# Expert weights loaded straight into their low halves, six halves asked for at once, all input tiles resident

**Profiler page.** One profiled execution on the slowest core, in us unless ns is written; L12 is line 12 of the kernel. 1 busy time (PEld: TensorE's weight loads), 2 busy tenths in 40 slices (PEclk: granted clock), 3 DMA queues, 4 the chain that ended last, 5 costly groups with the idle time before them and its releaser, 6 DMA issues.

```text
span 357.9 us, 5578 instructions
## 1 busy us (share of the span) xinstructions
PE 312.8 (87%) x1629; PEld 223.1 (62%) x1629; DVE 238.3 (67%) x557; ACT 170.6 (48%) x295; POOL 210.1 (59%) x227
## 2 busy tenths in 40 slices
PE   2786793587999999999999989589999999999964
PEld 1586793475888888888888767245556555553412
DVE  3878868861444344757678895998787978883313
ACT  1878881111333333333233224457777667586740
POOL 3386999746567676775656722885688887000000
PEclk9999887555999999999999999789999999999996
DMA  7999992405354555654344411469998999410113
GB/s 225 313 404 395 321 275 93 208 5 172 98 167 159 165 176 158 196 187 157 131 152 145 117 59 60 120 173 182 317 234 159 229 178 141 114 39 0 60 59 117
DMA packets 31003, 59.59 MB, mean 167 GB/s; under 512 B 5504, under 2 KB 5632, under 8 KB 30848
## 3 DMA queue, kind: packets, MB, share of 16 engines
q1 hardware_dynamic: 20864, 39.59, 31.4%
q0 software_dynamic: 7728, 18.62, 24.8%
q10 hardware_dynamic: 2384, 1.04, 1.1%
HBM read 38.52 MB, written 18.61 MB: 160 GB/s over the span
## 4 chain that ended last, share of the span: by engine, by line
PE 78%; DVE 11%; issue 4%; ACT 4%; DMA 2%; POOL 0%; SPq 0%; DVEq 0%; POOLq 0%; ACTq 0%
PE ps_s L1118 31%; PE ps_t L1050 10%; PE ps_o L1065 8%; PE ps_s L979 7%; PE ps_s L1039 7%; PE ps_t L1098 5%; PE ps_t L965 2%; PE ps_m L1010 2%; DVE hot_row L819 1%; DMA row_in<-in_L_attn_x_dram 1%; ACT probs L654 1%; PE ps_m L1022 1%; PE ps_m L1014 1%; DVE v_ones L890 1%; PE ps_o L1039 1%
## 5 line engine op out<-in xcount | busy, mean ns | idle before, releaser
L1118 PE MATMUL ps_s<-w_split,t_hi 128*128 x312 | 101.7, 407 | 2.2 <-issue 1.9
L654 ACT ACTIVATE probs<-ps_t 128x512 f32<-128x512 f32 x128 | 69.7, 596 | 31.7 <-PE ps_t L1050 30.1
L845 DVE TENSOR_REDUCE row_max<-ps_s 128x1 f32<-128x512 f32 x112 | 72.0, 683 | 12.5 <-PE ps_s L1039 12.0
L493 POOL TENSOR_TENSOR row_mid<-row_mid,bias_o 128x512 f32<-128x512 f32 x39 | 50.6, 1297 | 47.4 <-ACT row_mid L599 47.4
L599 ACT ACTIVATE row_mid<-row_mid 128x512 f32<-128x512 f32 x39 | 24.7, 632 | 94.7 <-DVE row_mid L866 94.7
L1118 PEld LDWEIGHTS ps_s<-w_split,t_hi 128*128 128x128 f32 x312 | 56.7, 192 | 13.7 <-issue 3.3
L1118 PE MATMUL ps_s<-w_split,t_lo 128*128 x156 | 61.9, 397 | 0.0
L1050 PE MATMUL ps_t<-q_t,k_head 128*128 128x512 f32 x128 | 57.0, 457 | 3.1 <-ACT probs L654 2.7
L519 POOL DMA_INDIRECT acc<-expert_rows,slots_i x32 | 49.7, 1552 | 14.5 <-issue 8.7
L1050 PEld LDWEIGHTS ps_t<-q_t,k_head 128*128 128x128 f32 x128 | 23.9, 191 | 43.7 <-ACT probs L654 31.4
L866 DVE TENSOR_TENSOR row_mid<-ps_s,bias_e 128x512 f32<-128x512 f32 x39 | 27.0, 692 | 32.1 <-PE ps_s L1118 30.9
(11 more groups left out here) (134 smaller groups left out, 431.1 us busy)
## 6 DMA issues: line engine op xcount, KB each, us to landing
expert_rows<-row_mid SPq DMA_DIRECT2D x39, 256.0 KB, 2.0
stage<-in_L_ffn_W_e_dram SPq DMA_DIRECT2D x16, 512.0 KB, 7.9
xn_rows<-row_mid SPq DMA_DIRECT2D x16, 256.0 KB, 6.2
acc<-in_L_attn_x_dram SPq DMA_DIRECT2D x16, 256.0 KB, 7.1
out_dram<-res SPq DMA_DIRECT2D x16, 256.0 KB, 2.0
row_in<-in_L_attn_x_dram SPq DMA_DIRECT2D x8, 256.0 KB, 6.2
w_split<-in_L_attn_x_dram SPq DMA_DIRECT2D x8, 256.0 KB, 8.6
bias_e<-in_L_ffn_b_e_dram SPq DMA_DIRECT2D x1, 2048.0 KB, 7.5
```

Of the source, the lines that this page charges most:

```text
L493: pool.tensor_tensor(row_mid[:, n % 4, :], row_mid[:, n % 4, :], bias_o[:], ALU.add).then_inc(y_done, 1)
L654: act.activation(probs[:, n % 2, j, :], ps_t[:, j % 2, :], ACT.Exp).then_inc(exp_done, 1)
L845: dve.tensor_reduce(row_max[:, b % 2, h, i:i + 1], score_bank(n), AX.X, ALU.max).then_inc(max_done, 1)
L1118: mm = pe.matmul(ps_s[:, n % 2, :], a[:, n % 2, ks], rhs, start=(k == 0), stop=(k == 3 * KC - 1))
```

**Old kernel.**

| | before |
|---|---|
| median of 3 runs | 362.17 us (360.97 to 363.67) |
| the profiled execution | 359.6 us, span 357.9 us |
| PE busy | 312.8 us (87%) |
| DVE busy | 238.3 us (67%) |
| POOL busy | 210.1 us (59%) |
| ACT busy | 170.6 us (48%) |
| DMA moved | 59.59 MB, mean 167 GB/s |

**Reference program.**

```python
xn = layernorm(x)                               # x: 4 x 512 x 512, f32, no scale or shift
qk = (xn @ Wqk.T + bqk).reshape(b, n, 8, 8, 2)  # 8 heads of 8
attn = softmax(q @ k.T) / 8                     # per head, 512 x 512
a = (attn @ v) @ Wo.T + bo
top = top_k(xn @ W_gate + b_gate, 2)            # 8 experts
y = mean over the two of relu(xn @ W_e[e] + b_e[e])   # W_e: 8 x 512 x 512
out = x + a + y
```

**Patch.** The ring of five stages is gone. A raw half is loaded into the place of its low half; ScalarE reads it there to make the high half, and GpSimd subtracts in place. The memory of the stages holds the input tiles 6 to 15, so that no input tile shares a buffer. Six weight halves are issued from ScalarE's queue at the start; SyncE issues the others, half i + 6 after the store of tile i, with no wait on GpSimd. The loads of `wo` and `bias_o` move from ScalarE's queue to SyncE's, behind the first store. ScalarE splits half 0 at tile 1, halves 1 and 2 at tile 2, then half i at tile i. The two semaphores per tile of the final accumulation become one.

```diff
-        stage = sb("stage", [P, RW, 2, F], F32, sub)
+        x_far = sb("x_far", [P, NT - RI, D], F32, sub)
...
+        def load_w(queue, c):
+            e, half = divmod(c, 2)
+            src = we[e].rearrange("(c p) h -> p c h", p=P)[:, 2 * half:2 * half + 2, :]
+            queue.dma_start(w_half(c, 1).bitcast(F32), src).then_inc(w_in[c], 16)
...
-            for i in range(RI):
+            for i in range(XF):
                 load_x(i)
-            load_w(0)
-            load_x(RI)
-            load_w(1)
-            load_x(RI + 1)
...
                 sp.wait_ge(xn_made, i + 1)
                 sp.dma_start(xn_dram[i * P:(i + 1) * P, :], row_mid[:, i % 4, :]).then_inc(xn_out[i % 4], 16)
-                if i + RI + 2 < NT:
-                    load_x(i + RI + 2)
-                if i + 2 < NT:
-                    load_w(i + 2)
+                if i == 0:
+                    sp.dma_start(wo_dst[:, :, 0:HD], wo_src).then_inc(wo_in, 16)
+                    sp.dma_start(wo_dst[:, :, HD:2 * HD], wo_src).then_inc(wo_in, 16)
+                    sp.dma_start(bias_o[:], bo.rearrange("(a d) -> a d", a=1).to_broadcast([P, D])).then_inc(bias_o_in, 16)
+                if i + XF < NT:
+                    load_x(i + XF)
+                if i + WF < 2 * NE:
+                    load_w(sp, i + WF)
...
-                pool.wait_ge(w_in[c % RW], 16 * (c // RW + 1))
+                pool.wait_ge(w_in[c], 16)
                 pool.wait_ge(w_hi_made, c + 1)
-                pool.tensor_tensor(w_split[:, e, 1, cs, :], stage[:, c % RW, :, :], w_split[:, e, 0, cs, :].bitcast(F32),
+                pool.tensor_tensor(w_half(c, 1), w_half(c, 1).bitcast(F32), w_half(c, 0).bitcast(F32),
                                    ALU.subtract).then_inc(w_lo_made, 1)
...
-            act.dma_start(wo_dst[:, :, 0:HD], wo_src).then_inc(wo_in, 16)
-            act.dma_start(wo_dst[:, :, HD:2 * HD], wo_src).then_inc(wo_in, 16)
-            act.dma_start(bias_o[:], row(bo)).then_inc(bias_o_in, 16)
+            for c in range(WF):
+                load_w(act, c)
...
-                if i >= 1:
-                    split_w(i - 1)
+                for c in {0: (), 1: (0,), 2: (1, 2)}.get(i, (i,)):
+                    split_w(c)
             hi(NT - 1)
-            split_w(NT - 1)
```

More of the change, by code:

```diff
@@ L32 @@
 RI = 6
-RW = 5
 RS = 3
 GROUPS = ((0, 2), (2, 4), (4, 8), (8, 12), (12, 16))
-RX = 14
+XF = 8
+WF = 6
 ROOT_AT = {1: 2, 4: 3, 8: 4}
@@ L180, in attention_and_experts @@
         weights_split = sem("weights_split")
-        x_in = [sem(f"x_in{s}") for s in range(RX)]
+        x_in = [sem(f"x_in{i}") for i in range(NT)]
         xn_out = [sem(f"xn_out{s}") for s in range(4)]
@@ L191, in attention_and_experts @@
         proj_kept = sem("proj_kept")
-        w_in = [sem(f"w_in{s}") for s in range(RW)]
+        w_in = [sem(f"w_in{c}") for c in range(2 * NE)]
         w_hi_made = sem("w_hi_made")
@@ L228, in attention_and_experts @@
         acc_in = [sem(f"acc_in{i}") for i in range(NT)]
-        ya_in = [sem(f"ya_in{i}") for i in range(NT)]
-        yb_in = [sem(f"yb_in{i}") for i in range(NT)]
+        y_in = [sem(f"y_in{i}") for i in range(NT)]
         y_relu = sem("y_relu")
@@ L292, in x_buf, with w_half @@
         def x_buf(i):
[L294 to L300, removed]
+            return row_in[:, i, :] if i < RI else x_far[:, i - RI, :]
+        def w_half(c, part):
+            e, half = divmod(c, 2)
+            return w_split[:, e, part, 2 * half:2 * half + 2, :]
+        def load_w(queue, c):
+            e, half = divmod(c, 2)
+            src = we[e].rearrange("(c p) h -> p c h", p=P)[:, 2 * half:2 * half + 2, :]
+            queue.dma_start(w_half(c, 1).bitcast(F32), src).then_inc(w_in[c], 16)
         def weight_buf(n):
@@ L330, in load_x @@
             def load_x(i):
[L331 to L342, removed]
-            for i in range(RI):
+                sp.dma_start(x_buf(i), x_rows[i * P:(i + 1) * P, :]).then_inc(x_in[i], 16)
+            for i in range(XF):
                 load_x(i)
-            load_w(0)
-            load_x(RI)
-            load_w(1)
-            load_x(RI + 1)
+            wo_src = wo.rearrange("(c p) k -> p c k", p=P)
+            wo_dst = weight_buf(2).rearrange("p (c k) -> p c k", c=KC)
             for i in range(NT):
@@ L353, in _ @@
                 sp.dma_start(xn_dram[i * P:(i + 1) * P, :], row_mid[:, i % 4, :]).then_inc(xn_out[i % 4], 16)
-                if i + RI + 2 < NT:
-                    load_x(i + RI + 2)
-                if i + 2 < NT:
-                    load_w(i + 2)
+                if i == 0:
[6 more added lines that the diff above has]
+                    load_w(sp, i + WF)
             sp.wait_ge(projected, NT)
             sp.wait_ge(proj_kept, NT)
-            sp.wait_ge(w_lo_made, 2 * NE)
-            sp.wait_ge(w_hi_made, 2 * NE)
             sp.dma_start(bias_e[:], be.rearrange("(a e) h -> a e h", a=1).to_broadcast([P, NE, F])).then_inc(bias_e_in, 16)
@@ L446, in _ @@
             for c in range(2 * NE):
-                e, half = divmod(c, 2)
                 if c in ROOT_AT:
                     root(ROOT_AT[c])
-                pool.wait_ge(w_in[c % RW], 16 * (c // RW + 1))
+                pool.wait_ge(w_in[c], 16)
                 pool.wait_ge(w_hi_made, c + 1)
-                cs = slice(2 * half, 2 * half + 2)
-                pool.tensor_tensor(w_split[:, e, 1, cs, :], stage[:, c % RW, :, :], w_split[:, e, 0, cs, :].bitcast(F32),
+                pool.tensor_tensor(w_half(c, 1), w_half(c, 1).bitcast(F32), w_half(c, 0).bitcast(F32),
                                    ALU.subtract).then_inc(w_lo_made, 1)
@@ L514, in _, with add_rows @@
                 pool.wait_ge(y_out[s], 16 * ((NS - s + 3) // 4))
-            def add_rows(i, r, before_it, landed):
-                pool.wait_ge(before_it[i], 16)
+            def add_rows(i, r, earlier):
+                pool.wait_ge(earlier[i], 16)
                 pool.indirect_dma_start(acc[:, i, :], None, y_dram,
                                         bass.IndirectOffsetOnAxis(ap=slots_i[:, r, i:i + 1], axis=0),
-                                        compute_op=ALU.add).then_inc(landed[i], 16)
+                                        compute_op=ALU.add).then_inc(y_in[i], 16)
             for i in range(NT + 2):
                 if i < NT:
-                    add_rows(i, 0, acc_in, ya_in)
+                    add_rows(i, 0, acc_in)
                 if i >= 2:
-                    add_rows(i - 2, 1, ya_in, yb_in)
+                    add_rows(i - 2, 1, y_in)
                 if i == NT // 2:
@@ L542, in _ @@
             act.dma_start(bias_p[:, 3 * HD:PW], row(bg)).then_inc(biases_in, 16)
-            wo_src = wo.rearrange("(c p) k -> p c k", p=P)
-            wo_dst = weight_buf(2).rearrange("p (c k) -> p c k", c=KC)
-            act.dma_start(wo_dst[:, :, 0:HD], wo_src).then_inc(wo_in, 16)
-            act.dma_start(wo_dst[:, :, HD:2 * HD], wo_src).then_inc(wo_in, 16)
-            act.dma_start(bias_o[:], row(bo)).then_inc(bias_o_in, 16)
+            for c in range(WF):
+                load_w(act, c)
             act.wait_ge(consts_ready, 2)
@@ L551, in split_w @@
             def split_w(c):
[L553 to L556, removed]
+                act.wait_ge(w_in[c], 16)
+                act.activation(w_half(c, 0), w_half(c, 1).bitcast(F32), ACT.Copy).then_inc(w_hi_made, 1)
             def hi(i):
@@ L566, in _ @@
                 act.wait_ge(norm_ready, 2 * (norm_group(i) + 1))
-                x_landed(act, i)
+                act.wait_ge(x_in[i], 16)
                 if i >= 4:
@@ L680, in moments @@
             def moments(i):
-                x_landed(dve, i)
+                dve.wait_ge(x_in[i], 16)
                 link(dve.bn_stats(stats[:, i % 4, :], x_buf(i)))
@@ L921, in result @@
                 m = misc_no[("out", b, i)]
-                dve.wait_ge(yb_in[n], 16)
+                dve.wait_ge(y_in[n], 32)
                 if n >= 4:
```

**Outcome.** New time over old: 1.0109, so slower.

| | before | after |
|---|---|---|
| median | 362.75 us (360.97 to 363.67, 4 runs) | 366.29 us (364.69 to 367.80, 4 runs) |
| ratio after / before | | 1.0109 (95%: 1.0064 to 1.0154) |
| profiled execution, span | 359.6, 357.9 us | 364.69, 362.9 us |
| ScalarE's first normalisation starts | 9.54 us | 11.55 us |
| third / fourth root on GpSimd starts | 30.38 / 41.23 us | 34.35 / 45.24 us |

The changed kernel is about 1.1% slower. The profiled execution of the kernel before, 359.6 us, is shorter than each of its four timed ones, so the two spans lie 5.0 us apart and the medians 3.5 us. TensorE's mean granted clock was nearly the same in both (0.930 and 0.929). Of the 5.0 us between the two spans, 4.0 us are there at the first gather, and 4.0 us are already there at the third root.

The account below looks back on a forecast made before the run. The prediction took the sixteen tiles' normalisation and projection, with DMA, ScalarE, VectorE and GpSimd nearly full, to set the pace for what follows. Terms -3, +0.8, +0.5 and about -1 us gave -2.7 us, near 359.3 us, range 355.5 to 363.5.

Parts of the forecast that it names:

- ScalarE's waits for a stage mostly vanish.: Normalisation and projection: of ScalarE's 4.4 us waiting for a stage, some 3 us before GpSimd's third root mostly go, -3 us.
- The bytes stay the same; what changes is when the weights land.: Normalisation and projection of the sixteen tiles: bytes, ScalarE's splits and GpSimd's subtractions unchanged, only the weights' landing times change; no separate size.
- From the third root on GpSimd is a full chain that the change doesn't shorten, and the shift reaches the end.: GpSimd: four subtractions (9.43 us), fourth root, eight subtractions (18.67 us) stay; the earlier gain shifts through to the kernel's end.
- Six issues hold ScalarE back, +0.5 us.: Kernel start: six weight issues replace three and, if the queue is full, delay ScalarE's first normalisation (9.54 us); +0.5 us.
- About -1 us for smaller stalls: Term of the sum for smaller stalls, not placed further in the kernel: about -1 us.
- The 0.8 us for the order of the splits: ScalarE's order: one more split early and another before the last tile cost about 0.5 to 1 us, entered as +0.8 us.
- The four terms: -3 us of waits, +0.8 us for split order, +0.5 us at the start, about -1 us for smaller stalls.
- The way to the other side: Kernel start: six issues stall ScalarE some 4 us, `wo` comes late, first tiles start later; about 365.5 us; slower given 0.10.

**Why the prediction was wrong.**

The forecast was 359.3 us, some 0.8% faster; it came out 1.1% slower, 366.29 against 362.75 us.

**The main cause.** Asking for six weight halves at once puts 3 MB of weights into DMA queues that are full at about 400 GB/s, ahead of the row tiles and the stores that the tiles need next. A store issued in the first 35 us took 10.0 us to land (median) and not 7.2 us, ScalarE started 2.0 us late behind its own six issues, and VectorE read row tile 8 at 25.31 us and not at 20.64 us. So VectorE's variance for tiles 8 to 11 comes late, GpSimd's third root moves from 30.38 to 34.35 us, and its fixed chain of subtractions ends at 65.22 us instead of 61.21 us. The routing on VectorE can't get going before that chain ends, and the first gather goes from 78.41 to 82.42 us. The old order of requests and splits with the new memory took 362.30 us, ratio 1.0010 to the kernel before; three halves instead of six, with SyncE as the issuer in both, brought 365.41 us down to 363.83 us, and the ratio from 1.0081 to 1.0019 (the trace of that kernel, of one of its longer executions, had the third root at 33.44 us and doesn't show the gain). And the loss passes through GpSimd: with the same loads but two more subtractions ahead of the third root and again of the fourth, the changed kernel took 362.61 us, ratio 0.9998 to the kernel before. Whether this second edit would make the kernel before faster too wasn't tried.

Point by point:

- *"ScalarE's waits for a stage mostly vanish."* Right: 4.4 us became 1.3 us, and the trace before has 3.0 us of them ahead of the third root, as estimated. But they weren't worth the 3 us of the sum. With the old order and the new memory ScalarE waited 5.9 us for weights, and the kernel was as fast as before.
- *"The bytes stay the same; what changes is when the weights land."* This is the step that failed. With the DMA engines full, weights that land earlier make other transfers land later. The sum had a term for the weights gained and none for what moved behind them: in the changed kernel VectorE waited 3.3 us for row tiles 8 to 10 and ScalarE 1.5 us for stores. Three tries to give the late ones back their place with six halves kept ended at 365.92, 366.69 and 366.25 us (`wo` and `bias_o` behind row tile 8; twelve row tiles at the start; the same with half 0 in its old place). In the last the wait for stores had grown to 6.4 us. The Trainium skill, page "DMA: Bandwidth & Descriptors", section "Queues, rings and completion order", says that each DMA engine takes turns between the queues that have work for it, and works through one queue's ring in order. In these traces row tile 8, which SyncE asks for, was read at 25.31 us with the six halves in ScalarE's queue and at 25.14 us with them ahead of it in SyncE's own, though it was asked for at 14.78 and at 19.32 us; so it came no earlier with the weights in the other queue, and how the engines share themselves out between the queues can't be read from this.
- *"From the third root on GpSimd is a full chain that the change doesn't shorten, and the shift reaches the end."* Right, with the sign turned: third root to first gather 48.03 us before and 48.07 us after. It holds more strictly than was argued, for the end of the stage. The forecast had VectorE reach the routing through the projections, and GpSimd with 4.56 us to spare before the gather. In fact GpSimd's last subtraction sets the routing's start: in the kernel before the last projection was copied at 56.56 us, and `mask` started at 61.60 us, 0.39 us after the last subtraction.
- *"Six issues hold ScalarE back, +0.5 us."* The size was off: the first normalisation came 2.0 us late, and in the trace VectorE is 2.0 us late up to row tile 7, half of what it is late at the third root. Yet with that hold taken away (SyncE issues the weights, first normalisation at 8.83 us) the kernel still took 365.41 us: ScalarE then waited 3.59 us for weight half 0, and SyncE was held at the issues.
- *"About -1 us for smaller stalls"*: nothing of it was found. The 0.8 us for the order of the splits wasn't measured apart. The four terms add up to -2.7 us, which from 362.17 us is 359.5 us and not 359.3 us.
- *The way to the other side*, a ScalarE stalled by some 4 us and a late `wo` at 365.5 us, named a time near the measured one, in part by luck: the stall was 2.0 us and taking it away gave back about 1 us, within the noise, and moving the `wo` and `bias_o` loads behind row tile 8 left 365.92 us.

Of the 5.0 us between the two spans, 1.0 us lies behind the first gather. Of it some 0.7 us fall at the handover from the experts to the attention: from the end of the last expert matmul (223.54 and 227.77 us in the chains of waits) to the first copy of `o_sum` (244.84 and 249.76 us) it took 21.30 and 21.99 us. The kernel with the old order and the new memory, as fast as the kernel before, took 22.14 us there, so these 0.7 us don't belong to the change; why they come in one execution and not in another wasn't tried.

What stays open: at three halves ahead the ratio is still 1.0018 and 1.0019, with intervals that reach below 1, so whether anything is left of the loss there can't be told. How the loss divides between late row tiles, late stores, ScalarE's late start and a late weight half 0 is open too: with six halves kept, each edit that shortened one of these waits lengthened another. The times inside the kernels come from one trace each.

**What to carry to other kernels.**

Where the DMA engines are full, a deeper prefetch is a reordering: list what each early request pushes back, and price the wait that this makes beside the one that it removes. Look at every engine whose chain ends when the next stage begins, not only at the chain of waits: the idle time of GpSimd before its third root (3.24 us before, 6.18 us after) was the cheap place to repair, by moving work that was ready ahead of a wait in that engine's program order (362.61 us). A forecast of how an edit moves the end should follow the engine that ends last at the stage boundary, here GpSimd at 61.2 us and not TensorE at 56.6 us.

**What the runs showed of the hardware.**

- A cast of 128 x 128 on VectorE took 0.23 us with GpSimd's subtractions over, 0.97 us in the kernel before, 1.30 us in the changed one, and 4.74 us in the kernel with three halves from SyncE, there until GpSimd's back-to-back subtractions of 2.3 us each were over. The two small comparisons behind it took 0.49 to 0.54 us in all, or 2.53 us while subtractions ran. The chain of waits shows these as VectorE's own work, with no wait. The Trainium skill, page "SBUF — State Buffer", section "Who interferes with whom", says that casts in the two-port modes contend with GpSimd for a shared pair of ports, as VectorE operations with two SBUF inputs do beside a GpSimd operation that reads SBUF, and that one of the two then waits in full. The traces agree, and in the longest case the cast, begun at 60.00 us, lasted over two subtractions, until 0.09 us after the last.
- In eight traces of the same routing the first gather came 37.2 us after the fourth root wherever eight subtractions stood between (37.16 to 37.22 us in seven, 37.43 us in one), while the last projection lay anywhere from 56.56 to 62.21 us.
- The time of an issue grew as requests queued up: for weight halves on ScalarE's queue from 0.46 us for the first to 2.65 us for the sixth, and on SyncE's queue 7.19 us for six behind eight row tiles. An engine that has to compute next pays for that: ScalarE's first work moved from 7.99 to 10.14 us. The six issues at the same place took 6.12, 6.31 and 7.16 us in three kernels that don't differ up to there.
